# The second aggregate's add moved to GpSimd, and one of four normed pieces moved from ACT to VectorE

### Which function is being tuned?

```python
x = _layernorm(x + _L0_gnn_ref(...))      # ends in: agg @ W_l2 + x @ W_r2 + b2
x = _layernorm(x + _L1_gnn_ref(...))
def _L1_gnn_ref(x, edge_src, edge_dst, W1, b1, W_self, W_neigh, b_sage, W2, b2):
    h = relu(x @ W1 + b1)
    h_neigh = segment_sum(h[edge_src], edge_dst) / maximum(deg, 1.0)[:, None]
    h2 = relu(h @ W_self + h_neigh @ W_neigh + b_sage)
    return relu(h2 @ W2 + b2)
```

### What was edited?

GpSimd does the add `n_acc = n_acc + n_a2` for node unit 2s after its gathers for edge unit s, and for node unit 2s + 1 after its scatters for edge unit s - 7; VectorE did it before, at turn h. Of the four pieces of each of the two normalisations of a node unit, VectorE computes the first with one `tensor_scalar` (multiply, add), and ACT the other three. Two semaphores (`ny_v`, `my_v`) are added, with waits on them at PE and at SyncE's loads and stores. VectorE's loop runs to lag 14 in place of 13.

```diff
--- before.py
+++ after.py
@@ -725,9 +725,13 @@
 
             nc.scalar.activation(root, values, ACT.Sqrt, bias=eps[:, 0:1], scale=1.0 / D).then_inc(q[name][u], 1)
 
-        def norm_pieces(q, name, u, z, y, scale, shift):
-
-            for j in range(G):
+        def norm_piece_dve(q, name, u, z, y, scale, shift):
+
+            nc.vector.tensor_scalar(rows(y)[:, 0, :], rows(z)[:, 0, :], scale[:, 0:1], shift[:, 0:1], ALU.mult, ALU.add).then_inc(q[name][u], 1)
+
+        def norm_pieces(q, name, u, z, y, scale, shift, groups=range(G)):
+
+            for j in groups:
                 last = nc.scalar.activation(rows(y)[:, j, :], rows(z)[:, j, :], ACT.Identity, bias=shift[:, j:j + 1], scale=scale[:, j:j + 1])
             last.then_inc(q[name][u], 1)
 
@@ -1331,7 +1335,7 @@
         def hop_l2_phase(acc_table, to_table):
 
             q = take(N_UNITS, ["nz", "nbn", "nsd", "nrs", "nsh", "ny", "ntr", "ncp", "nlin", "nhid", "mlin", "mhid", "mmix", "madd", "mz",
-                               "mbn", "msd", "mrs", "msh", "my"],
+                               "mbn", "msd", "mrs", "msh", "my", "ny_v", "my_v"],
                      [("acc", 16), ("first", 16), ("second", 16), ("st", 16)])
             q.update(take(E_UNITS, ["idx", "lin", "sum", "bn", "sq", "ss", "max", "sd", "inv", "norm", "tr", "hid", "scan", "scale", "post", "rows",
                                     "sidx", "acc_e", "out"],
@@ -1355,7 +1359,49 @@
 
                 @block.gpsimd
                 def _(pool):
-                    gather_and_scatter(pool, q, raw, out_rows, R4, T45, ["sum"], LATE, ("sidx", "rows", "half"))
+                    limit = pool.to_reg(bound)
+
+                    def add(t, n):
+                        if t.valid(n):
+                            pool.wait_ge(s_tp, 4)
+                            t.passed(q["acc"], n)
+                            t.passed(q["first"], n)
+                            nc.gpsimd.tensor_tensor(n_acc[:, n % NS, :], n_acc[:, n % NS, :], n_a2[:, n % NS, :], ALU.add).then_inc(q["nz"][n], 1)
+
+                    def body(te, t):
+                        for s in range(ES):
+                            te.value(q["idx"], s)
+                            te.value(q["sum"], s - 4)
+                            for name in ("sidx", "rows", "half"):
+                                te.value(q[name], s - LATE)
+                        for n in range(NS):
+                            t.value(q["acc"], n)
+                            t.value(q["first"], n)
+                        for s in range(ES):
+                            if te.valid(s):
+                                pool.wait_ge(s_tp, 4)
+                                te.passed(q["idx"], s)
+                                te.passed(q["sum"], s - 4)
+                                for j in range(G):
+                                    nc.gpsimd.indirect_dma_start(
+                                        raw[:, s, j, :], None, R4[:, :],
+                                        bass.IndirectOffsetOnAxis(ap=idx_g[:, s, j:j + 1], axis=0)).then_inc(q["gath"][s], 16)
+                            add(t, 2 * s)
+                            u = s - LATE
+                            if te.valid(u):
+                                pool.wait_ge(s_tp, 4)
+                                for name in ("sidx", "rows", "half"):
+                                    te.passed(q[name], u)
+                                for j in range(G):
+                                    nc.gpsimd.indirect_dma_start(
+                                        T45[:, :], bass.IndirectOffsetOnAxis(ap=idx_s[:, u % 4, j:j + 1], axis=0),
+                                        out_rows[:, u % 4, j, :], None,
+                                        bounds_check=limit, oob_is_err=False).then_inc(q["scat"][u % 4], 16)
+                            add(t, 2 * s + 1)
+
+                    dual_turns(pool, body, lag=2 * LATE)
+                    for s in range(ES):
+                        pool.wait_ge(q["scat"][s], q["scat"].base[s] + 64 * in_slot(E_UNITS, ES, s))
 
                 @block.sync
                 def _(sp):
@@ -1368,7 +1414,11 @@
                             if t.valid(h):
                                 t.passed(q["nz"], h - NS)
                                 load_part(sp, t, h, T23, 0, rows(n_a2[:, h, :]), q["first"])
+                                t.value(q["ny"], h - NS)
+                                t.value(q["ny_v"], h - NS)
+                                sp.wait_ge(s_tp, 4)
                                 t.passed(q["ny"], h - NS)
+                                t.passed(q["ny_v"], h - NS)
                                 load_rows(sp, t, h, acc_table, n_acc[:, h, :], q["acc"])
                             n = h - 4
                             if t.valid(n):
@@ -1376,7 +1426,11 @@
                                 load_part(sp, t, n, T23, D, rows(n_a3[:, n % 4, :]), q["second"])
                             n = h - 17
                             if t.valid(n):
+                                t.value(q["my"], n)
+                                t.value(q["my_v"], n)
+                                sp.wait_ge(s_tp, 4)
                                 t.passed(q["my"], n)
+                                t.passed(q["my_v"], n)
                                 sp.dma_start(unit_rows(to_table, t.row(n, UNIT)), n_out[:, n % 4, :]).then_inc(q["st"][n], 16)
                             u = half(h, 7)
                             if u is not None and te.valid(u):
@@ -1426,6 +1480,7 @@
                             n = h - 5
                             if t.valid(n):
                                 t.passed(q["ny"], n)
+                                t.passed(q["ny_v"], n)
                                 t.passed(q["ncp"], n - 1)
                                 transposes(ps[4], rows(n_y[:, n % NS, :])).then_inc(q["ntr"][n], 1)
                             u = half(h, 2)
@@ -1474,7 +1529,7 @@
                             if t.valid(n):
                                 t.passed(q["msh"], n)
                                 t.passed(q["st"], n - 4)
-                                norm_pieces(q, "my", n, n_z[:, n % NS, :], n_out[:, n % 4, :], m_rs[:, n % 4, :], m_sh[:, n % 4, :])
+                                norm_pieces(q, "my", n, n_z[:, n % NS, :], n_out[:, n % 4, :], m_rs[:, n % 4, :], m_sh[:, n % 4, :], range(1, G))
                             n = h - 7
                             if t.valid(n):
                                 t.passed(q["mlin"], n)
@@ -1514,7 +1569,7 @@
                                 t.passed(q["nsh"], n)
                                 t.passed(q["ntr"], n - NS)
                                 t.passed(q["mz"], n - NS)
-                                norm_pieces(q, "ny", n, n_acc[:, n % NS, :], n_y[:, n % NS, :], n_rs[:, n % 4, :], n_sh[:, n % 4, :])
+                                norm_pieces(q, "ny", n, n_acc[:, n % NS, :], n_y[:, n % NS, :], n_rs[:, n % 4, :], n_sh[:, n % 4, :], range(1, G))
 
                     dual_turns(act, body, lag=14, lead=3)
 
@@ -1554,6 +1609,17 @@
                             if t.valid(n):
                                 t.passed(q["mrs"], n)
                                 shift_rows(q, "msh", n, m_stats, m_rs, m_sh)
+                            n = h - 4
+                            if t.valid(n):
+                                t.passed(q["nsh"], n)
+                                t.passed(q["ntr"], n - NS)
+                                t.passed(q["mz"], n - NS)
+                                norm_piece_dve(q, "ny_v", n, n_acc[:, n % NS, :], n_y[:, n % NS, :], n_rs[:, n % 4, :], n_sh[:, n % 4, :])
+                            n = h - 14
+                            if t.valid(n):
+                                t.passed(q["msh"], n)
+                                t.passed(q["st"], n - 4)
+                                norm_piece_dve(q, "my_v", n, n_z[:, n % NS, :], n_out[:, n % 4, :], m_rs[:, n % 4, :], m_sh[:, n % 4, :])
                             u = half(h, 3)
                             if u is not None and te.valid(u):
                                 te.passed(q["lin"], u)
@@ -1595,10 +1661,6 @@
                                 te.passed(q["estr"], u - 4)
                                 te.passed(q["scale"], u)
                                 mean_rows_plus(q, u, out_rows[:, u % 4, :, D:2 * D], ps[2], scale, wide["L2_b2"])
-                            if t.valid(h):
-                                t.passed(q["acc"], h)
-                                t.passed(q["first"], h)
-                                nc.vector.tensor_tensor(n_acc[:, h, :], n_acc[:, h, :], n_a2[:, h, :], ALU.add).then_inc(q["nz"][h], 1)
                             n = h - 1
                             if t.valid(n):
                                 t.passed(q["nz"], n)
@@ -1617,7 +1679,7 @@
                                 t.passed(q["msh"], n - 4)
```

(2 more changed lines are left out.)

### Where does the old version spend its time?

One profiled execution on the slowest core, in us unless ns is written; L12 is line 12 of the kernel. 1 busy time (PEld: TensorE's weight loads), 2 busy tenths in 40 slices (PEclk: granted clock), 3 DMA queues, 4 the chain that ended last, 5 costly groups with the idle time before them and its releaser, 6 DMA issues. The chain is left out here.

```text
span 8452.2 us, 145588 instructions
## 1 busy us (share of the span) xinstructions
PE 5920.1 (70%) x31574; PEld 4136.8 (49%) x31574; DVE 5126.5 (61%) x14004; ACT 4320.3 (51%) x10294; POOL 5604.5 (66%) x4923
## 2 busy tenths in 40 slices
PE   0222227778787677687777778888677777699998
PEld 0222225666566455565555556666433333355554
DVE  1212214444444355687787767777666666599999
ACT  0000002234444355598888878888522222277777
POOL 0777777767777766466566644444366666599999
PEclk9555559999989788899999989999888888799999
DMA  9888866689999899988898889999522222244443
GB/s 317 297 286 290 294 229 205 212 266 320 328 332 336 233 239 243 246 261 261 261 277 265 272 249 307 306 308 309 178 68 74 77 80 79 79 144 147 147 147 122
DMA packets 1310954, 1920.99 MB, mean 227 GB/s; under 512 B 169869, under 2 KB 632177, under 8 KB 1310672
## 3 DMA queue, kind: packets, MB, share of 16 engines
q1 hardware_dynamic: 1098502, 1471.88, 51.1%
q0 software_dynamic: 150528, 289.36, 16.6%
q10 hardware_dynamic: 61690, 157.43, 5.1%
HBM read 1036.71 MB, written 929.20 MB: 233 GB/s over the span
## 5 line engine op out<-in xcount | busy, mean ns | idle before, releaser
L670 POOL DMA_INDIRECT hop_raw<-R,idx_g x784 | 839.8, 1071 | 469.4 <-issue 392.5
L679 POOL DMA_INDIRECT T<-hop_rows,idx_s x784 | 848.9, 1083 | 426.2 <-issue 217.8
L1652 POOL DMA_INDIRECT layer_raw<-R,idx_g x392 | 433.8, 1107 | 573.9 <-issue 564.3
L789 PE MATMUL ps<-ident,first_raw 128*128 128x128 f32 x392 | 109.0, 433 | 811.6 <-DMA first_raw<-in_x_dram,idx_g 811.6
L1890 POOL DMA_INDIRECT T<-att_rows,idx_s x392 | 390.7, 997 | 366.2 <-ACT att_rows L1986 263.7
L646 POOL DMA_INDIRECT edges_raw<-R,idx_g x392 | 430.3, 1098 | 208.8 <-issue 180.7
L670 POOL DMA_INDIRECT first_raw<-in_x_dram,idx_g x392 | 417.5, 1065 | 227.4 <-issue 124.0
L810 ACT COPY first_xt<-ps 128x512 f32<-128x512 f32 x98 | 57.4, 585 | 973.3 <-PE ps L789 973.3
L1881 POOL DMA_INDIRECT s_h<-xa,idx_t x392 | 409.3, 1044 | 185.4 <-issue 140.8
L2136 POOL TENSOR_TENSOR inv_root<-f_var,minus_half 128x12 f32<-128x12 f32 x204 | 478.2, 2344 | 56.6 <-DVE f_var L2277 56.6
L837 DVE COPY first_rows<-row_place 128x16 f32 (+1 forms) x98 | 18.3, 187 | 795.7 <-PE ps L796 795.7
(11 more groups left out here) (301 smaller groups left out, 20705.9 us busy)
## 6 DMA issues: line engine op xcount, KB each, us to landing
T<-fill SPq DMA_DIRECT2D x196, 512.0 KB
T<-fill ACTq DMA_DIRECT2D x196, 512.0 KB
hop_na<-T SPq DMA_DIRECT2D x392, 256.0 KB
layer_nag<-T SPq DMA_DIRECT2D x196, 512.0 KB
T<-fill ACTq DMA_DIRECT2D x196, 264.0 KB
hop_nag<-T SPq DMA_DIRECT2D x196, 264.0 KB
f_ag<-T SPq DMA_DIRECT2D x196, 264.0 KB
R<-edges_rows SPq DMA_DIRECT2D x196, 256.0 KB
```

The lines of the kernel that those rows point to most:

```text
L670: nc.gpsimd.indirect_dma_start(raw[:, s, j, :], None, from_table[:, :], bass.IndirectOffsetOnAxis(ap=idx_g[:, s, j:j + 1], axis=0)).then_i ...
L679: nc.gpsimd.indirect_dma_start(to_table[:, :], bass.IndirectOffsetOnAxis(ap=idx_s[:, u % 4, j:j + 1], axis=0), rows_out[:, u % 4, j, :], None,
L789: last = nc.tensor.transpose(ps[s % 2][:, j * P:(j + 1) * P], raw[:, s, j, :], ident[:, :])
L1652: nc.gpsimd.indirect_dma_start(raw[:, s, j, :], None, R5[:, :], bass.IndirectOffsetOnAxis(ap=idx_g[:, s, j:j + 1], axis=0)).then_inc(q["ga ...
```

### How long did it take before?

| | |
|---|---|
| Median of 3 runs | 8474.3 us (8468.12 to 8483.31) |
| Profiled execution | 8454.02 us, span 8452.2 us |
| Busy over the whole span | PE 70%, DVE 61%, ACT 51%, POOL 66% |
| Stretch 3800 to 4300 us, busy | PE 381.87, DVE 390.45, ACT 434.82, POOL 305.16 us of 500.00 |
| The same stretch | granted PE clock 0.94, DMA share 0.87, 264 GB/s |

### Faster or slower?

Change in run time: +0.67%.

The changed kernel takes 8530.67 us (8522.79 to 8539.99); the kernel before, beside it, 8472.29 us. The ratio is 1.0067, with a 95% interval of 1.005 to 1.0085: slower by about 58 us. All of it arises in the phase that was changed: the first store of its node output starts at 3651 us in both, the last at 5060.3 us instead of 4988.0 us, 72 us later in the profiled executions, whose spans differ by 69 us. In this and all later rounds the kernel before ran beside the new ones (8458 to 8498 us by round), so it is the ratios that can be compared from round to round.

A forecast was written before the change was run, and what follows sets the result against it. GpSimd was taken to bound the fused phase: 12.55 us of transfers and gaps plus two adds with gaps, 15.3 to 16.5 us per pair. Taking 15.5, +1.0 us times 98 pairs gave about +97 us: 8570 us, range 8430 to 8690.

The forecast's parts named there:

- GpSimd becomes the limit: Fused phase of second-hop edges and second-layer nodes: GpSimd, with two adds, needs 15.3 to 16.5 us per pair against 14.5.
- The warning on the other side of the forecast: GpSimd's gather gaps hide slack: 13.2 us per pair with adds, ACT saving kept, near 8,350 us; chance of faster 0.22.
- VectorE about even: VectorE in the fused phase loses two adds of 0.68 us per pair and gets four short pieces, about even.
- ACT's saved time turns into waiting for the added aggregate: Fused phase: ACT saves 1.7 us per pair by two fewer pieces per node unit, but waits for GpSimd's add instead.
- ACT sets the pace with the ring: Before the change, ACT, busiest at 87%, sets the fused phase's pace with the ring through PE and VectorE, 14.5 us per pair.

The follow-up runs named there:

- the short add: The whole change with GpSimd's add cut to 8 of 512 columns, the other 504 left out, against the kernel before: 8445.48 us, ratio 0.9981.
- the pieces alone: Kernel before with two pieces per node unit moved from ACT to VectorE, add still on VectorE: 8321.97 us, 0.9832; with 208 memsets moving VectorE's code, 0.9996.
- The add alone: Kernel before with only the add moved to GpSimd, ACT keeping all eight pieces: 8395.63 us, 0.9927; with 48 memsets moving VectorE's code, 1.005.

### Why the direction was right and the mechanism wrong

The main cause of the loss is GpSimd's 512-column f32 add, which reads two SBUF buffers while VectorE works: VectorE's instructions are held up until it ends. VectorE's busy time rises from 11.3 to 13.0 us per pair of node units, and with the add cut to 8 columns it is 11.1 us and the kernel takes 0.9981 of the time before instead of 1.0067. That run keeps the order, the waits and the pieces. The slower outcome was forecast, but for another reason: the cost was expected on GpSimd and arose on VectorE. That much of the right direction was luck.

- **"GpSimd becomes the limit": wrong, and it is the step that failed.** The sum added two adds to 12.55 us of transfers and gaps and came to 15.3 to 16.5 us per pair. The adds cost 1.33 us each, inside the range taken, but the "issue" gaps shrank from 257 us in 1,000 to about 122 us and the transfers from 8.8 to 8.4 us per pair, so that GpSimd needs 849 / 66 = 12.9 us per pair of 15.15. It waits for loads for most of the rest. The gaps that went had been no work: 1.79 us ahead of each unit's first gather, which before the change starts 0.80 us after VectorE's index copy in 65 of 69 units. The warning on the other side of the forecast, that these gaps hide slack and GpSimd needs 13.2 us, was right in that, not in its conclusion of a gain. With another operation of 0.57 us and the short add in the add's place, GpSimd was longer in its order and the kernel no slower (0.9977 against 0.9981).
- **"VectorE about even": right for the plain work, wrong in sum.** Two adds of 0.68 us went and four pieces came, at 0.36 us each with the short add, where nothing held them up; with it VectorE needed 11.1 us per pair against 11.3. The missing term is what GpSimd's adds do to VectorE: 1.9 us per pair. A shift row of 128x4 went from 152 to 615 ns on average and back to 156 ns with the short add; 44 of 131 took over 0.3 us, and each of these ended within 0.04 us of an add's end. Such a price can't be read from rows of GpSimd; the rows of VectorE in a phase where both compute were the place to look for it.
- **"ACT's saved time turns into waiting for the added aggregate": right in the waiting, not in its reason.** ACT fell from 870.59 to 733.22 us in 1,000, and its wait for PE rose from 108.9 to 237.4 us. With the pieces moved, the add left on VectorE and the code fetched as before, that wait was 219.0 us as well, so most of it doesn't come from the add on GpSimd. PE's own wait for VectorE was 226.2 us before and 229.6 us after.
- **"ACT sets the pace with the ring": incomplete.** Before the change, VectorE stood still twice per loop iteration, 116 us in 1,000 at those two places (95 us labelled "issue", 20 us a wait for ACT), while part of its loop was fetched. With VectorE's code moved by 48 tiny instructions these stops and the fetches were gone, and the kernel before took 0.9828 of its time. With these stops in place, ACT's relief is worth nothing: the pieces alone, with VectorE's loop fetched in each iteration as before, took 0.9996. Without the stops, they again gave nothing against the kernel before without stops (0.9832 against 0.9828), there beside a DMA share of 0.99 in both kernels.
- **The size.** 97 us were forecast, 58 us came. The add alone accounts for 0.5% of 0.67% where the code is fetched in each iteration, and costs 1.0% where it isn't. With VectorE's code moved by 100 instructions in both kernels, which removes one of the two stops, the whole change costs 0.8%. The add alone and the pieces alone, as first built, seemed to be gains of 0.7% and 1.7%; they had lost the stops, by their place, and held equal in place they are a loss and nothing.

Not every VectorE operation grows beside the adds, in the same stretch of 1,000 us. The shift row, with its inputs in SBUF, takes 615 ns on average in the kernel with the adds and 153 ns in the one whose GpSimd operations in that place are a ramp of 0.57 us that reads no SBUF and an add of 8 columns. A VectorE operation that reads one of its inputs from PSUM takes 663 ns with and without GpSimd's adds. By what mechanism the add holds VectorE up, no run here shows.

What stays open: the whole change without any fetches in the loop wasn't run, nor a GpSimd operation as long as the add that leaves VectorE alone; the one that was run held GpSimd 0.44 us less than the add. Cutting the add also lets VectorE have the sum about 1 us earlier; the ramp took back 0.54 us of that at no cost, and the rest isn't separated from the hold-ups. The gain of 0.6 to 1.7% expected from the short add didn't come (0.9981), in line with pieces that give nothing. Nor is it shown why the pieces' gain vanishes in the placement without fetches; the full DMA share there is a candidate, not a finding.

### What carries over to other kernels?

That GpSimd has room doesn't make it free to move elementwise work with SBUF inputs there (here it cost VectorE 1.9 us per pair): look at what VectorE does at that moment, and count the time by which its small instructions grow (here a shift row from 152 to 615 ns). An "issue" gap isn't work for that label alone: see whether it goes on until another engine's instruction ends (here 0.80 us past the end of VectorE's index copy, in 65 of 69 units). When halves of a change don't add up, compare the fetched instruction packets and the idle time at the head of each loop before comparing anything else: some tens of instructions more or fewer ahead of it moved a loop of about 300 instructions in or out of being fetched again, here worth 1.2 to 1.7%, more than the change itself.

### What did the runs show of the hardware that was not expected?

- A VectorE loop of 291 to 341 instructions was fetched again in every iteration or hardly at all, by its place: 83 to 90 packets in the stretch from 3800 to 4800 us against 0 to 3. Ten kernels agree with borders every 128 instructions (126 to 132 fit, with a border at instruction 2003; the packets are of 8.2 KB, 1.52 MB / 186), three packets touched without fetches (85 packets in the whole run), four with (184 to 187). The stops at the head of the loop lasted up to 3.3 us and at the border 12 instructions further up to 4.6 us in the kernel before.
- A stop of VectorE alone spreads. Removing both took the kernel's DMA share from 0.88 to 0.99 and the granted clock of TensorE from 0.94 to 1.00, with the same PE work per unit closer together (4665 PE instructions in the 1,000 us before, 5346 then).
- A GpSimd ramp of 128x504 f32 took 0.57 us beside VectorE's work, where one of 392 int32 columns took 0.76 us in the setup; the estimate of 1 us made from that was too long.
